# The 20-row distance product from bf16 to fp32r, with its operands cast on GpSimd

### What is the reference?

```python
# 3125 nodes of 256 values, 100000 edges sorted by dst
q, k, v = linear(x, wq, bq), linear(x, wk, bk), linear(x, wv, bv)
scores = jnp.sum(q[dst] * k[src], axis=-1) * scale
scores = scores + (edge_weight[:, None] @ we + be)[:, 0]
attn = softmax of the scores over the edges of each dst
out = jax.ops.segment_sum(v[src] * attn[:, None], dst, num_segments=n)
x = layer_norm(x + out + linear(x, ws, bs), g1, b1)
...  # a feed-forward layer, then 32 routed experts of 64 hidden units
```

### Which lines change?

The distance product's two operands become fp32r (fp32 storage, read by TensorE in a form that takes one pass), in a new piece of on-chip memory. The term rows are still loaded as bf16. GpSimd casts the rhs once, and casts each half turn's 20 x 1024 term rows one half turn ahead of their use, between its one-hots. TensorE waits for the cast in place of the load, and the sync engine's next load of rows into a bf16 buffer waits for the cast in place of the distance products.

```diff
+        ROWS_AT_COL = SBLK * SUB * TABW + LOADG * CHUNK
+        ROWS_COLS = 2 * LOADG * CHUNK
+        with nc.sbuf_tensor("rows_r", [P, ROWS_AT_COL + ROWS_COLS + GC * LO], F32R) as rows_r:
+            pass
+        dist_r = rows_r[0:GC * DIST, ROWS_AT_COL:ROWS_AT_COL + ROWS_COLS].rearrange("p (s c) -> p s c", s=2)
+        rhs_r = rows_r[0:GC * DIST, ROWS_AT_COL + ROWS_COLS:ROWS_AT_COL + ROWS_COLS + GC * LO]
         arena = sb("arena", [P, ARENA])
...
             def put(g, j, i):
                 if j % LOADG == LOADG - 2 and not (isinstance(i, int) and i == TURNS - 1):
-                    sp.wait_ge(dist_done, g + 2)
+                    sp.wait_ge(rows_cast, 2 * i + j // LOADG + 2)
                     load_rows(2 * i + j // LOADG + 2, j // LOADG)
...
+            def cast_rows(n, s, loads):
+                pool.wait_ge(rows_in[s], 16 * 3 * loads)
+                wait_from(pool, dist_done, LOADG * (n - 1))
+                pool.sem_inc(pool_mark, 1)
+                nc.gpsimd.tensor_copy(dist_r[:, s, :], dist_rows[:, s, :]).then_inc(rows_cast, 1)
+
+            pool.wait_ge(dist_in, 16 * (1 + GC))
+            nc.gpsimd.tensor_copy(rhs_r, dist_rhs[:, :]).then_inc(rows_cast, 1)
+            pool.wait_ge(ones_set, 1)
+            cast_rows(0, 0, 1)
+
             def pool_one_hots(g, j, i):
...
+                if j % LOADG == 4 and not (isinstance(i, int) and i == TURNS - 1 and h):
+                    cast_rows(2 * i + h + 1, 1 - h, i + 1 + h)
                 if j % LOADG in OWN:
                     return
...
-            pe.wait_ge(dist_in, 16 * (1 + GC))
-            pe.wait_ge(ones_set, 1)
...
                 if j % LOADG == 0:
-                    pe.wait_ge(rows_in[j // LOADG], 16 * 3 * loads)
+                    pe.wait_ge(rows_cast, 2 * loads + j // LOADG)
                 c = j % LOADG * CHUNK
-                mm(bank[2 + s][:, 0:GC * LO], dist_rows[:, j // LOADG, c:c + CHUNK], dist_rhs[:, :], start=True,
+                mm(bank[2 + s][:, 0:GC * LO], dist_r[:, j // LOADG, c:c + CHUNK], rhs_r, start=True,
                    stop=True).then_inc(dist_done, 1)
```

More of the change, by code:

```diff
@@ L206, in gnn_moe @@
         dist_rows = view(LOADG * CHUNK)[0:GC * DIST, :].bitcast(BF16).rearrange("p (s c) -> p s c", s=2)
+        assert at[0] == ROWS_AT_COL
+        at[0] += ROWS_COLS + GC * LO
         assert at[0] <= edges_end
@@ L304, in gnn_moe @@
         terms_stored = sem("terms_stored")
-        codes_held, pool_x_ready = sem("codes_held"), sem("pool_x_ready")
+        codes_held, pool_x_ready, rows_cast = sem("codes_held"), sem("pool_x_ready"), sem("rows_cast")
         code_set, idx_set, rel_set, tabT_done, tab_set, keep_set = (sem(n) for n in (
```

### What does the profiler show before the change?

The page is one execution under the profiler, slowest core; times in us unless marked ns, Lnnn a source line. Parts: engine busy times, 40 slices in busy tenths (PEclk is TensorE's granted clock), DMA queues, the critical chain, the costliest instruction groups (busy, mean ns, idle before and its releaser), DMA issues.

```text
span 1764.8 us, 41101 instructions
## 1 busy us (share of the span) xinstructions
PE 1638.7 (93%) x9862; PEld 1301.8 (74%) x9862; DVE 1073.7 (61%) x2995; ACT 942.5 (53%) x2928; POOL 720.5 (41%) x1148
## 2 busy tenths in 40 slices
PE   6979999999999999999689999999999998984887
PEld 5967777777777777777578888888888877972544
DVE  6816777777777777777555555555555547985221
ACT  4747888888888888888433333333333334540111
POOL 0036666666666666666111111111011104762554
PEclk9989999999999999999899999999999998985887
DMA  7252333333333333333631111122222130123662
GB/s 183 67 142 75 95 94 95 94 95 94 95 95 94 95 94 95 95 95 95 152 86 73 71 73 72 72 76 78 78 78 78 71 75 13 63 71 105 187 181 81
DMA packets 215819, 164.28 MB, mean 93 GB/s; under 512 B 41023, under 2 KB 207884, under 8 KB 212547
## 3 DMA queue, kind: packets, MB, share of 16 engines
q1 hardware_dynamic: 184826, 96.77, 20.6%
q0 software_dynamic: 16544, 57.40, 9.2%
q10 hardware_dynamic: 14400, 9.55, 1.9%
HBM read 82.33 MB, written 85.50 MB: 95 GB/s over the span
## 4 chain that ended last, share of the span: by engine, by line
PE 87%; DMA 3%; DVE 3%; issue 2%; ACT 2%; another core or an unknown queue 1%; ACTq 1%; POOL 0%; POOLq 0%; DVEq 0%
PE bank L1480 31%; PE bank L1513 16%; PE bank L1501 12%; PE bank L1464 9%; PE bank L1520 3%; PE bank L1545 3%; PE bank L1401 3%; PE bank L1553 2%; DMA arena<-adj,gidx 1%; PE bank L1614 1%; PE bank L1611 1%; PE bank L1602 1%; PE bank L1406 1%; PE bank L1408 1%
## 5 line engine op out<-in xcount | busy, mean ns | idle before, releaser
L820 ACT ACTIVATE arena<-bank,tables 128x128 f32<-128x128 f32 x2048 | 583.7, 368 | 127.2 <-PE bank L1464 127.0
L1480 PE MATMUL bank<-arena 128*125 128x128 f32 x4096 | 584.0, 286 | 1.1 <-ACT arena L820 1.1
L1480 PEld LDWEIGHTS bank<-arena 128*125 128x125 f32 x4096 | 486.4, 187 | 117.3 <-issue 115.8
L654 POOL TENSOR_SCALAR arena<-iota_row,held 128x125 f32<-128x125 f32 x768 | 463.1, 614 | 237.6 <-PE bank L1480 215.0
L1143 DVE SCALAR_TENSOR_TENSOR arena<-arena,tables,bank 125x128 f32<-125x128 f32 x1023 | 351.3, 343 | 191.3 <-PE bank L1480 186.1
L1513 PE MATMUL bank<-V,arena 125*125 125x256 f32 x1250 | 296.9, 382 | 5.6 <-ACT arena L846 5.6
L846 ACT COPY arena<-bank 125x500 f32<-125x500 f32 (+1 forms) x175 | 90.7, 532 | 379.1 <-PE bank L1520 379.1
L1117 DVE TENSOR_TENSOR arena<-iota_row,tables 128x250 f32<-128x250 f32 x640 | 266.9, 417 | 9.0 <-issue 8.8
L1513 PEld LDWEIGHTS bank<-V,arena 125*125 125x125 f32 x1250 | 223.8, 189 | 38.1 <-ACT arena L846 10.3
L674 POOL COPY gidx<-arow 125x1 uint32 (+1 forms) x25 | 37.5, 1498 | 461.5 <-DVE wk_sb L1184 461.5
L1184 DVE CUSTOM_DVE_ANT_0 arena<-arena 125x3200 f32<-125x3200 f32 x25 | 87.3, 3493 | 222.6 <-ACT arena L829 222.6
(11 more groups left out here) (239 smaller groups left out, 1618.0 us busy)
## 6 DMA issues: line engine op xcount, KB each, us to landing
adj<-arena SPq DMA_DIRECT2D x512, 125.0 KB
q_dram<-arena ACTq DMA_DIRECT2D x25, 125.0 KB
wq_sb<-q_dram SPq DMA_DIRECT2D x25, 125.0 KB, 7.6
rows_dram<-tables SPq DMA_DIRECT2D x25, 125.0 KB
rows_dram<-x SPq DMA_DIRECT2D x25, 125.0 KB
arena<-term_rows SPq DMA_DIRECT2D x192, 8.0 KB
V<-in_x SPq DMA_DIRECT2D x5, 560.0 KB
tables<-in_x SPq DMA_DIRECT2D x5, 560.0 KB
```

What stands on the lines that cost most here:

```text
L654: ins = nc.gpsimd.tensor_scalar(Xs[:, j % STAGES, k, :], iota_row[:, 0:TILE], held[:, h, c:c + 1], None, ALU.is_equal)
L820: ins = nc.scalar.activation(Ys[:, q, k, :], bank[2 + s][:, k * LO:(k + 1) * LO], ACT.Relu, scale=nval_tab[:, bass.ds(i, 1)])
L1480: ins = mm(o, Xs[:, j % STAGES, k, :], Ys[:, j % STAGES, k, :], start=(k % SUB == 0), stop=(k % SUB == SUB - 1))
```

### How fast was the old version?

| | before |
|---|---|
| median of 3 runs | 1766.36 us |
| the profiled execution's own time, beside its span | 1766.58 us, 1764.8 us |
| TensorE busy in the span | 1638.7 us (93%) |
| granted TensorE clock, mean of the execution; of 250 to 850 us | 0.956; 1.00 |
| chain of waits that ended last, share on TensorE | 87%, of it `product` 31% and `distances` 9% |
| ScalarE `columns` blocks, 2048, busy; idle before them | 583.7 us; 127.2 us, 127.0 of it until a distance product |
| VectorE sums, 1023, busy; idle before them | 351.3 us; 191.3 us, 186.1 of it until a product |
| VectorE one-hots, 640, busy | 266.9 us |
| distance products, 512, mean of one | 385 ns |

### Faster or slower?

Run time went up by 38.6%.

The changed kernel takes 2446.56 us (median of 8 runs, 2445.41 to 2448.05), against 1765.39 us before (8 runs): a ratio of 1.3858, 95% interval [1.3843, 1.3873]. It is 681 us slower. The profiled execution spans 2447.3 us at a mean granted TensorE clock of 0.685 (0.956 before).

The account below looks back on a forecast made before the run. The prediction took TensorE to bound the 512-group loop. From 1766.4 us it took 90 us for shorter groups and added 8 us for casts and start, giving 1684 us, range 1655 to 1768.

Parts of the forecast that it names:

- 90 us less: Over the loop's 512 groups: a period shorter by 0.17 to 0.18 us was to save 87 to 92 us.
- TensorE bounds the loop and the others wait for it: In the 512-group loop: TensorE sets the period of 1.39 us, while ScalarE needs only 1.14 us a group.
- a group of 1.21 us: In the loop: the period expected with fp32r, about 1.21 us, still above ScalarE's 1.14 us.
- The two steps of 0.1 us around the distance product: Before and after the bf16 product: each start-to-start step some 0.1 us longer than streaming, product costing about 0.41 us a group.
- the expected price of 0.23 us: In each group of the loop: the distance product in fp32r should cost about 0.23 us.
- The clock stays as it was: TensorE's clock in the loop: the prediction states no change of it and gives it no size.
- The cast on GpSimd: On GpSimd: one added cast of 1024 elements per eight groups, estimated at 1 to 2.5 us.
- casts and start: In the loop and before it: 5 us for gain held back by GpSimd, 3 us for the first casts.
- The way to the other side: Around the 20-row product: the 0.1 us steps stay and casts add delay, about 1775 us; chance of slower 0.14.

### Why was the prediction wrong?

The prediction was 1684 us, faster; the measured time is 2446.56 us. The main cause: in the loop, but for its first 3 us, TensorE ran at a granted clock of 0.50, 1.2 GHz, where the kernel before had 1.00, 2.4 GHz, but for a few microseconds. A group of the loop took 2.71 us instead of 1.39, and 677 of the 681 us are lost between the first and the last distance product.

With the fp32r operands widened to 128 rows by zeros, the loss went away, the clock was 1.00 and the kernel took 1745.3 us. With the kernel before and one more 20-row bf16 product of only 16 columns in each group, the clock stayed at 0.50 and the kernel took 2560.27 us without any fp32r in the loop. A third run shows that the casts are not the cause either: with the change's casts and waits kept and the product back in bf16, it took 1769.27 us at the higher clock.

Of the 1.33 us that a group became longer (1.39 to 2.72 us in the timelines), 1.14 us are the step from 1.39 to 2.53 us, the lower clock on the work as it was, and 0.19 us the slower load of weights; over 512 groups that is about 584 and 97 us. The change would probably have lost time at the higher clock, too: after the one fp32r product of 20 rows that ran between fp32 passes at 1.00, before the clock fell, the next pass began 0.43 us from its start, against 0.32 us for bf16. By that an estimate for the higher clock is 0.11 us a group or 56 us more than before, not 90 us less.

Point by point:

- *TensorE bounds the loop and the others wait for it, and a group of 1.21 us would still be above ScalarE's 1.14 us.* The first half is right, before and after. The second left out what else holds shorter groups up: with 128-row bf16 operands TensorE needed 1.09 us a group and the loop took 1.28 us, VectorE waiting for the stores of `adj`; with 128-row fp32r operands and the casts TensorE needed 1.11 us and the loop took 1.34 us, TensorE waiting for GpSimd's one-hots.
- *The two steps of 0.1 us around the distance product come from the change of type, because in the attention fp32 gives way to fp32r without such a loss.* This is the step that failed first. The products compared there have 125 and 128 rows; the distance product has 20. With 128 rows the steps are gone in bf16 (1.09 us a group where nothing else holds it up) and in fp32r (1.11 us), and with 20 rows fp32r has the one behind the product longer than bf16: 0.43 against 0.32 us from start to start at the higher clock, 0.72 against 0.53 us at the lower. So the expected price of 0.23 us was that of a 128-row product. The steps were also under-sized: 128 rows in bf16 took off 0.30 us a group (1.39 to 1.09 us) and not 0.2, since the eight fp32 passes became shorter as well, 1.04 instead of 1.14 us.
- *The clock stays as it was.* The prediction took this for granted without a word, and it is the step that cost most: some 584 of the 681 us. The profile of before shows a clock of 1.00 in the loop, but 0.50 from 142 to 144 us: that loop had to win the higher clock back, with groups of some 2.5 us, and the changed loop, with groups of 2.72 us, did not.
- *The cast on GpSimd costs 1 to 2.5 us each, and casts and start some 8 us together.* The cast measured 1.03 us; with all of it kept and the product in bf16 the kernel was 0.35% slower [0.22%, 0.49%], about 6 us. That is well sized for a loop of 1.39 us a group. For the shorter groups that the prediction was about it isn't shown: in the run with 128-row fp32r operands, GpSimd stood 125 us between 200 and 800 us ahead of its casts, for the loads of rows and the distance products.
- *The way to the other side: the steps come with the 20 rows and stay, 1775 us.* Its mechanism was right; its price left out both the longer load of fp32r weights and the clock, so it fell short by 670 us.

The Trainium skill, "TensorEngine Tiling (Array Packing)", section "Tiling Modes", says that changing the tiling mode drains TensorE, and lists arrays of 64 and of 32 rows as modes beside the one of 128 rows. That the 20-row product runs in such a mode is not shown here. The traces agree in effect: the weight loader stood idle 0.23 and 0.44 us around each 20-row product at 1.2 GHz, and not at all around the same product with 128 rows, where nothing else held TensorE up. The skill's "TensorE: Matmul & The Clock Gate", section "Weight-path perf modes — Fast Weight Load (FWL) and DoubleRow", has the fast load of weights for 128 weights of types other than FP32, about twice as fast when measured; the traces agree, with 98 ns for the 128-row bf16 weights and 190 ns for the fp32r ones at 2.4 GHz, if fp32r is taken with FP32, whose weights took 187 ns there.

Open: no run shows whole groups with 20-row fp32r at the higher clock, so whether the loop would hold that clock once there isn't known, and the 56 us stay an estimate from single products. A run meant to raise the clock, the changed kernel with a bf16 product added in each of the first 16 groups, did not get it up (2462.42 us). Nor do the runs tell whether the time lost around the 20-row product is itself what TensorE's clock answers to, or something that goes with it; they show only which loops raised it.

### What carries over to other kernels?

Before a product is judged by its type, look at its number of rows against its neighbours': a product of few rows among full ones pays on both sides, and filling its operands with zero rows took 3.3% off this kernel (1705.98 against 1761.98 us) where the new type made it slower. Compare the step from one start to the next only between products of like shape. And look at the granted clock of the first groups of a loop: if the loop starts at the lower clock and rises, as here, a small loss can decide whether it does: 0.19 us more a group around the 20-row product left this whole loop at half speed.

### What was not expected of the hardware?

TensorE at 100% busy in the profile (550.00 of 550 us) stayed at a granted clock of 0.50 for over 1380 us: busy by the profile did not bring the higher clock. A product of 16 columns, 0.19 us long itself, made a kernel 800 us slower (2560.27 against 1761.98 us): with it in each group, the clock stayed at 0.50. And taking 0.30 us a group off TensorE (1.39 to 1.09 us) with 128-row bf16 operands shortened the loop by only 54 us (709.1 to 655.0 us) of the 152 us that 512 groups would give, since VectorE then waited for the stores of `adj`; that loop is of the slowest of the run's four executions, 1718.21 us with a median of 1705.98 us.
